# New step lists for the middle images, the mask ahead of the scores of the last queries' maxima, and MLP weights prepared in steps of the last iterations

**Profiler page.** One profiled execution on the slowest core, in us unless ns is written; L12 is line 12 of the kernel. 1 busy time (PEld: TensorE's weight loads), 2 busy tenths in 40 slices (PEclk: granted clock), 3 DMA queues, 4 the chain that ended last, 5 costly groups with the idle time before them and its releaser, 6 DMA issues.

```text
span 1684.7 us, 38169 instructions
## 1 busy us (share of the span) xinstructions
PE 1602.5 (95%) x14471; PEld 1350.1 (80%) x14471; DVE 1415.4 (84%) x2865; ACT 937.8 (56%) x1715; POOL 901.0 (53%) x1434
## 2 busy tenths in 40 slices
PE   4799999999999999999999998759999999999998
PEld 4688788878878878878887886448999999999997
DVE  4678888888888888888888887549999999999997
ACT  2466677677667667667766766433344334434343
POOL 5567767776776776777677676302222222222222
PEclk8999999999999999999999999769999999999999
DMA  4324324333343442433433332301211111121111
GB/s 140 101 80 131 118 91 121 114 108 105 118 120 96 126 119 86 129 113 100 115 115 112 101 108 86 81 28 53 63 57 61 60 61 60 57 63 58 60 57 48
DMA packets 139612, 152.52 MB, mean 91 GB/s; under 512 B 19238, under 2 KB 134566, under 8 KB 139430
## 3 DMA queue, kind: packets, MB, share of 16 engines
q1 hardware_dynamic: 139430, 150.08, 30.0%
HBM read 51.32 MB, written 34.01 MB: 51 GB/s over the span
## 4 chain that ended last, share of the span: by engine, by line
PE 89%; DVE 6%; issue 1%; ACT 1%; POOL 1%; DMA 0%; SPq 0%; POOLq 0%; DVEq 0%
PE banks L64 14%; PE banks L66 13%; PE banks L65 13%; PE banks L1571 10%; PE banks L1192 9%; PE banks L1244 9%; PE banks L1222 8%; PE banks L1195 4%; DVE maxima L878 4%; PE banks L1579 3%; PE banks L1256 2%; PE banks L1156 1%; PE banks L1267 1%; PE banks L1561 1%; DMA w_in<-in_w_mlp 0%
## 5 line engine op out<-in xcount | busy, mean ns | idle before, releaser
L64 PE MATMUL banks<-rounded 128*128 128x324 f32 (+3 forms) x1510 | 529.6, 351 | 16.4 <-POOL rounded L59 11.7
L878 DVE TENSOR_REDUCE maxima<-banks 128x2 f32<-128x648 f32 (+2 forms) x448 | 382.5, 854 | 133.6 <-PE banks L1195 128.8
L66 PE MATMUL banks<-rounded 128*128 128x324 f32 (+3 forms) x1510 | 480.4, 318 | 0.0
L65 PE MATMUL banks<-rounded 128*128 128x324 f32 (+3 forms) x1510 | 479.2, 317 | 0.0
L1075 ACT ACTIVATE probs<-banks 128x648 f32<-128x648 f32 (+2 forms) x512 | 336.7, 658 | 182.1 <-PE banks L1222 176.5
L753 POOL TENSOR_SCALAR_AFFINE_SELECT probs<-probs 128x256 f32<-128x256 f32 (+2 forms) x512 | 237.3, 472 | 207.6 <-ACT probs L1075 207.6
L64 PEld LDWEIGHTS banks<-rounded 128*128 128x128 f32 (+1 forms) x1510 | 272.9, 181 | 55.8 <-issue 20.6
L65 PEld LDWEIGHTS banks<-rounded 128*128 128x128 f32 (+1 forms) x1510 | 273.9, 181 | 13.8
L66 PEld LDWEIGHTS banks<-rounded 128*128 128x128 f32 (+1 forms) x1510 | 271.2, 180 | 14.2
L1192 PE MATMUL banks<-kst,qst 96*128 96x324 bf16 (+2 forms) x1536 | 246.0, 251 | 22.0 <-DVE maxima L878 18.9
L1420 POOL TENSOR_TENSOR probs<-probs 128x64 f32<-128x64 f32 x81 | 24.0, 296 | 421.2 <-DVE probs L1480 421.2
(11 more groups left out here) (112 smaller groups left out, 2770.7 us busy)
## 6 DMA issues: line engine op xcount, KB each, us to landing
qst<-parts SPq DMA_DIRECT2D x192, 162.0 KB, 2.9
kst<-parts SPq DMA_DIRECT2D x192, 162.0 KB, 2.7
early<-in_xT SPq DMA_DIRECT2D x32, 588.0 KB, 4.3
early<-xq_dram SPq DMA_DIRECT2D x81, 128.0 KB, 2.0
probs<-h_dram SPq DMA_DIRECT2D x81, 128.0 KB, 2.2
out_rows<-probs SPq DMA_DIRECT2D x81, 128.0 KB, 1.7
h_dram<-h_rows SPq DMA_DIRECT2D x32, 256.0 KB
xq_dram<-x_n SPq DMA_DIRECT2D x32, 256.0 KB
```

Of the source, the lines that this page charges most:

```text
L64: pe.matmul(dst, a[0], b[0], start=start, stop=False)
L65: pe.matmul(dst, a[0], b[1], start=False, stop=False)
L66: return pe.matmul(dst, a[1], b[0], start=False, stop=stop)
L878: dve.tensor_reduce(maxima[half][0:rows, c, h:h + nh].rearrange("p (a h) -> p a h", a=2), src, AX.X, ALU.max).then_inc(maxp_free, 1)
```

**Timings so far.**

| | before |
|---|---|
| median of 3 runs | 1686.41 us (1684.88 to 1689.87) |
| profiled execution: own time, span | 1686.46 us, 1684.7 us |
| granted clock, mean | 0.978 |
| PE busy, share of the span | 1602.5 us, 95% |
| DVE busy | 1415.4 us, 84% |
| ACT busy | 937.8 us, 56% |
| POOL busy | 901.0 us, 53% |
| PE busy in 600 to 1000 us (images in the middle) | 396.04 of 400 us |
| PE busy in 1100 to 1120 us (between the phases) | 8.52 of 20 us |
| PE busy in 1250 to 1600 us (MLP tiles) | 350.00 of 350 us |

**Reference program.**

```python
h = tok(x, W, b)                                  # 32 x 196 x 256, from patches of 768
h = concatenate([h, txt], axis=1)                 # 32 x 324 x 256
n = layernorm(h)
q, k, v = split_heads(n @ Wq + bq), split_heads(n @ Wk + bk), split_heads(n @ Wv + bv)   # 16 heads of 16
att = softmax(where(tril, q @ k.T / sqrt(16), -inf))
h = h + merge_heads(att @ v) @ Wo + bo
def fp4_linear(x, w):                             # blocks of 16 along the last dimension
    return fp4_quant_dequant(x) @ fp4_quant_dequant(w).T
n = layernorm(h)
h = h + fp4_linear(silu(fp4_linear(n, w_gate)) * fp4_linear(n, w_up), w_down)            # 704 wide
```

**Patch.** Three parts: the order of the steps in the five main lists; the mask's matmul comes first in each bank for `c == 2` (queries 196 to 323) and starts the group there; and the six pieces of the MLP's weights are steps `mlp turn` of the last two iterations of the first phase (their tiles and semaphores move to `Shared`), instead of a loop ahead of the second phase.

```diff
 PE_STEPS = [
-    ("max", 2, 6, 2), ("tok", 2), ("max", 2, 2, 2), ("tok", 2), ("max", 2, 0, 2), ("tok", 1), ("attend", 1, 0),
-    ("exp", 2, 0), ("max", 1, 4, 4), ("xnT", 0), ("xnT", 1), ("exp", 2, 1), ("attend", 1, 1), ("tok", 1),
-    ("max", 2, 4, 2), ("tok", 1), ("exp", 3, 2), ("tok", 1), ("attend", 1, 2), ("max", 1, 0, 4), ("exp", 3, 1),
-    ("qk", 0), ("max", 0, 0, 8), ("tok", 1), ("exp", 2, 3), ("qk", 1), ("exp", 3, 0), ("max", 0, 8, 8), ("neg", 0),
-    ("qk", 2), ("exp", 2, 2), ("max", 2, 14, 2), ("tok", 1), ("qk", 3), ("max", 2, 10, 2), ("exp", 3, 3),
-    ("attend", 2, 0), ("attend", 2, 1), ("attend", 2, 2), ("max", 2, 8, 2), ("tok", 1), ("attend", 3, 0),
-    ("attend", 3, 1), ("attend", 3, 2), ("v", 0), ("exp", 0, 1), ("max", 1, 12, 4), ("turn", 0), ("exp", 0, 3),
-    ("turn", 1), ("tok", 1), ("exp", 0, 0), ("max", 1, 8, 4), ("turn", 2), ("exp", 0, 2), ("v", 1),
-    ("max", 2, 12, 2), ("turnback", 0), ("exp", 1, 0), ("turnback", 1), ("attend", 0, 0), ("attend", 0, 1),
-    ("attend", 0, 2), ("v", 2), ("exp", 1, 1), ("neg", 1), ("proj", 0), ("exp", 1, 3), ("proj", 1), ("exp", 1, 2),
+    ("max", 2, 2, 2), ("max", 2, 0, 2), ("attend", 1, 0), ("xnT", 0), ("tok", 2), ("max", 2, 6, 2),
+    ("attend", 1, 1), ("attend", 1, 2), ("xnT", 1), ("exp", 2, 0), ("max", 1, 4, 4), ("tok", 2), ("exp", 2, 1),
+    ("tok", 1), ("max", 2, 4, 2), ("tok", 1), ("exp", 3, 2), ("tok", 1), ("max", 1, 0, 4), ("exp", 3, 1),
+    ("tok", 2), ("max", 0, 0, 8), ("qk", 0), ("tok", 1), ("exp", 2, 3), ("tok", 1), ("max", 0, 8, 8), ("neg", 0),
+    ("exp", 2, 2), ("qk", 1), ("qk", 2), ("exp", 3, 0), ("max", 2, 14, 2), ("attend", 2, 0), ("attend", 2, 1),
+    ("attend", 2, 2), ("tok", 1), ("exp", 3, 3), ("max", 2, 10, 2), ("qk", 3), ("attend", 3, 0), ("attend", 3, 1),
+    ("attend", 3, 2), ("max", 2, 8, 2), ("exp", 0, 1), ("turn", 0), ("turn", 1), ("exp", 0, 0), ("max", 1, 12, 4),
+    ("turn", 2), ("exp", 0, 3), ("v", 0), ("exp", 0, 2), ("max", 1, 8, 4), ("turnback", 0), ("turnback", 1),
+    ("attend", 0, 0), ("exp", 1, 0), ("max", 2, 12, 2), ("v", 1), ("exp", 1, 1), ("attend", 0, 1), ("attend", 0, 2),
+    ("proj", 0), ("neg", 1), ("exp", 1, 2), ("v", 2), ("proj", 1), ("exp", 1, 3),
 ]
...
 PE_LAST = [
...
-     ("turn", 1), ("turn", 2), ("turnback", 0), ("turnback", 1), ("proj", 0), ("proj", 1)],
+     ("turn", 1), ("turn", 2), ("mlp turn", 0), ("turnback", 0), ("turnback", 1), ("mlp turn", 1), ("proj", 0),
+     ("proj", 1), ("mlp turn", 2), ("mlp turn", 3), ("mlp turn", 4), ("mlp turn", 5)],
     [],
 ]
...
 DVE_STEPS = [
-    ("max", 2, 6, 2), ("max", 2, 2, 2), ("max", 2, 0, 2), ("x2 stats",), ("max", 1, 4, 4), ("xnT", 0), ("w", 0),
...
+    ("max", 2, 2, 2), ("x2 stats",), ("max", 2, 0, 2), ("max", 2, 6, 2), ("xnT", 0), ("xnT", 1), ("max", 1, 4, 4),
...
 DVE_LAST = [
...
-     ("turnback", 0), ("turnback", 1), ("proj", 0), ("proj", 1)],
-    [("x2 stats",), ("x2 scale",), ("x2 y",), ("x2 t",), ("x2 q",)],
+     ("mlp turn", 0), ("turnback", 0), ("turnback", 1), ("mlp turn", 1), ("proj", 0), ("proj", 1)],
+    [("x2 stats",), ("mlp turn", 2), ("mlp turn", 3), ("x2 scale",), ("x2 y",), ("mlp turn", 4), ("x2 t",),
+     ("x2 q",), ("mlp turn", 5)],
 ]
...
 ACT_LAST = [
...
-     ("turnback", 0), ("turnback", 1)],
-    [("x2 norm",), ("x2 sq",)],
+     ("mlp turn", 0), ("turnback", 0), ("turnback", 1), ("mlp turn", 1)],
+    [("mlp turn", 2), ("mlp turn", 3), ("x2 norm",), ("mlp turn", 4), ("x2 sq",), ("mlp turn", 5)],
 ]
...
                 rows = w - q0
+                mask_first = c == NC - 1
+
+                def mask(a):
+                    return pe.matmul(maxp[0:rows, a, 0:per * w].rearrange("p (h w) -> p h w", w=w)[:, :, q0:w],
+                                     identb[0:rows, 0:rows],
+                                     mask_qk[0:rows, 0:rows].unsqueeze(1).to_broadcast([rows, per, rows]),
+                                     start=mask_first, stop=not mask_first, skip_group_check=True)
+
                 for a in range(2):
+                    if mask_first:
+                        mask(a)
                     for x in range(per):
                         h = h0_ + a * per + x
-                        pe.matmul(maxp[0:rows, a, x * w:(x + 1) * w], qst[other][0:ROWS, h, q0:w],
-                                  kst[other][0:ROWS, h, 0:w], start=x == 0, stop=False, skip_group_check=True)
-
-                    ins = pe.matmul(maxp[0:rows, a, 0:per * w].rearrange("p (h w) -> p h w", w=w)[:, :, q0:w],
-                                    identb[0:rows, 0:rows],
-                                    mask_qk[0:rows, 0:rows].unsqueeze(1).to_broadcast([rows, per, rows]),
-                                    start=False, stop=True, skip_group_check=True)
+                        ins = pe.matmul(maxp[0:rows, a, x * w:(x + 1) * w], qst[other][0:ROWS, h, q0:w],
+                                        kst[other][0:ROWS, h, 0:w], start=x == 0 and not mask_first,
+                                        stop=x == per - 1 and mask_first, skip_group_check=True)
+                    if not mask_first:
+                        ins = mask(a)
                 ins.then_inc(maxp_ready, 1)
...
+            def mlp_turn(m):
+                i, j = divmod(m, 2)
+                if m == 0:
+                    pe.wait_ge(expp_free, claims[EXPP])
+                    pe.wait_ge(h0_done, NI)
+                elif m == 1:
+                    pe.wait_ge(maxp_free, claims[MAXP])
+                else:
+                    pe.wait_ge(shared.w_kept, m - 1)
+                pe.wait_ge(shared.weights_in[i], 32 if i == 2 else 16)
+                room, src = shared.w_room[j], shared.w_nat[i]
...
+                ins.then_inc(shared.w_turned, 1)
```

More of the change, by code:

```diff
@@ L189 @@
 DVE_STEPS = [
-    ("max", 2, 6, 2), ("max", 2, 2, 2), ("max", 2, 0, 2), ("x2 stats",), ("max", 1, 4, 4), ("xnT", 0), ("w", 0),
[L191 to L195, removed]
+    ("max", 2, 2, 2), ("x2 stats",), ("max", 2, 0, 2), ("max", 2, 6, 2), ("xnT", 0), ("xnT", 1), ("max", 1, 4, 4),
+    ("w", 0), ("w", 1), ("w", 2), ("max", 2, 4, 2), ("w", 3), ("w", 4), ("w", 5), ("max", 1, 0, 4), ("w", 6),
+    ("w", 7), ("max", 0, 0, 8), ("x2 scale",), ("x2 y",), ("w", 8), ("max", 0, 8, 8), ("x2 t",), ("max", 2, 14, 2),
+    ("max", 2, 10, 2), ("patches",), ("x2 q",), ("max", 2, 8, 2), ("turn", 0), ("turn", 1), ("max", 1, 12, 4),
+    ("turn", 2), ("v", 0), ("max", 1, 8, 4), ("turnback", 0), ("turnback", 1), ("max", 2, 12, 2), ("v", 1), ("h0",),
+    ("proj", 0), ("v", 2), ("proj", 1),
 ]
@@ L218 @@
 ACT_STEPS = [
[L219 to L223, removed]
+    ("xnT", 0), ("xnT", 1), ("exp", 2, 0), ("exp", 2, 1), ("exp", 3, 2), ("x2 norm",), ("exp", 3, 1),
+    ("attend", 1, 2), ("qk", 0), ("exp", 2, 3), ("neg", 0), ("exp", 2, 2), ("x2 sq",), ("qk", 1), ("exp", 3, 0),
+    ("qk", 2), ("exp", 3, 3), ("attend", 2, 2), ("qk", 3), ("attend", 3, 2), ("exp", 0, 1), ("part 1", 0),
+    ("exp", 0, 0), ("part 1", 1), ("exp", 0, 3), ("exp", 0, 2), ("turnback", 0), ("turnback", 1), ("exp", 1, 0),
+    ("attend", 0, 2), ("exp", 1, 1), ("neg", 1), ("exp", 1, 2), ("xn",), ("exp", 1, 3),
 ]
@@ L244 @@
 POOL_STEPS = [
[L245 to L248, removed]
+    ("x2 root",), ("h0b",), ("exp", 2, 0), ("exp", 2, 1), ("exp", 3, 2), ("exp", 3, 1), ("neg", 0), ("exp", 2, 3),
+    ("exp", 2, 2), ("rest", 0), ("exp", 3, 0), ("exp", 3, 3), ("rest", 1), ("last", 0), ("exp", 0, 1),
+    ("exp", 0, 0), ("last", 1), ("exp", 0, 3), ("exp", 0, 2), ("x2 out",), ("neg", 1), ("exp", 1, 0), ("exp", 1, 1),
+    ("root",), ("patches lo",), ("exp", 1, 2), ("exp", 1, 3),
 ]
@@ L267 @@
 SP_STEPS = [
-    ("piece in",), ("patches in",), ("neg out", 0), ("text",), ("stack", 0, 0), ("stack", 0, 2), ("stack", 1, 0),
-    ("stack", 1, 2), ("stack", 2, 2), ("stack", 2, 0), ("neg out", 1), ("piece out",), ("h1 store",), ("x2 store",),
+    ("piece in",), ("patches in",), ("text",), ("neg out", 0), ("stack", 0, 0), ("stack", 0, 2), ("stack", 2, 0),
+    ("stack", 1, 0), ("stack", 2, 2), ("stack", 1, 2), ("piece out",), ("x2 store",), ("neg out", 1), ("h1 store",),
 ]
@@ L304, in active @@
         return k.it < 0
-    if kind == "mlp weights":
+    if kind in ("mlp weights", "mlp turn"):
         return True
@@ L436, in __init__ @@
         self.xq = [early.take(D) for _ in range(2)]
+        rounded, banks = Carver(self.rounded), Carver(self.banks)
+        self.wgu_hi, self.wgu_lo = (rounded.take(KD, 2 * FF) for _ in range(2))
+        self.wd_hi, self.wd_lo = (rounded.take(len(KH), D) for _ in range(2))
+        self.turn_h, self.gu = banks.take(2 * BANK), banks.take(3 * BANK)
+        self.w_turned, self.w_hi_done, self.w_kept = sem("w_turned"), sem("w_hi_done"), sem("w_kept")
+        half = FF // 2
+        self.w_last = FF - (len(KH) - 1) * P
+        self.w_room = room = (self.gu, self.turn_h)
+        self.w_out = [[(room[j][:, 0:2 * BANK].rearrange("p (a n) -> p a n", a=2)[:, :, 0:half],
```

(75 more changed lines are left out.)

**After the run.** Change in run time: +0.80%.

| | before | after |
|---|---|---|
| median | 1686.44 us (1684.88 to 1690.01, 5 runs) | 1700.48 us (1696.14 to 1706.04, 5 runs) |
| ratio to before, 95% interval | | 1.0080 (1.0061 to 1.0099) |
| profiled execution: own time, span | 1686.46, 1684.7 us | 1706.04, 1704.3 us |
| granted clock, mean | 0.978 | 0.971 |
| PE busy in 100 to 600 us, in 600 to 1000 us | 494.71, 396.04 us | 486.08, 388.87 us |

The change makes the kernel 0.8% slower. The profiled execution of after is the slowest of its five, 5.6 us above the median, so lengths are taken from stretches of it, not from its total.

A forecast was written before the change was run, and what follows sets the result against it. TensorE was taken to bound both phases, losing time in the middle images only where maxima steps wait for VectorE to empty the one buffer. 1686.4 + 12 + 6 - 6 - 6 = 1692.4 us, range 1674 to 1706 us.

The forecast's parts named there:

- Two maxima steps side by side: Start of each middle iteration: roughly 1.05 us lost instead of 0.66, +0.4 us an image, +12 us over 30 iterations.
- The tighter spacings further on: Fewer chunks between some later maxima and exponentials leave holes on TensorE: 0.2 us an image, +6 us.
- The mask ahead: Maxima steps end in the longer 324-column matmul, hiding the next fp32 weight load: 0.2 us an image, -6 us.
- The weights' steps give 6 us: Between the phases, most MLP weight work falls into waits of the last normalisation chain; projection slips about 1 us: -6 us.
- the multiplication by 30 equal iterations: Main lists: per-image costs taken over 30 iterations, +12 us for the pair, +6 for spacings, -6 for the mask.
- The way to the other side: Spacings cost nothing, fewer bf16/fp32 switches save 0.3 us an image: 1677 us; chance of faster by over 0.3%: 0.34.

**Why the prediction was right, and where it missed.**

**The main cause** of the measured 14 us is the new order of the main lists. With the new lists as the only difference (mask behind the scores and the weights' steps in both) the kernel took 1704.08 instead of 1678.79 us: 25 us lost. The weights' steps alone took the kernel from 1687.86 to 1678.79 us, 9 us gained, and the mask ahead of the scores gave some 2 us, which the intervals do not separate from nothing. 25 - 9 - 2 is the measured 14 us. Two thirds of the 25 us (17.0) are lost in the 28 equal iterations of the middle, most of it in the one wait between two maxima steps side by side.

**Two maxima steps side by side cost 0.4 us an image net: right.** The prediction read that a step may start 1.15 us after the last mask of the step before, that two such waits of 0.33 us stood in each image, and that the new pair would lose 1.05 us once. In the changed kernel TensorE has nothing to do for 1.08 us once an image. The pair put into the kernel before, in place of one of its waits of 0.33 us, made an iteration 0.71 us longer (32.27 to 32.98) and the kernel 20 us slower, against 1.05 - 0.33 = 0.72 us foreseen.

**The tighter spacings further on cost 0.2 us an image: in keeping, not isolated.** With the lists alone changed an iteration grew from 32.27 to 32.87 us. That is 0.60 us, and 0.42 of it are the pair's 1.08 us less the two waits of 0.33 us. No run separates the other 0.18 us by place.

**The mask ahead saves 0.2 us an image by hiding a weight load: right in sign, too large.** It took an iteration from 32.87 to 32.73 us with the new lists and from 32.27 to 32.21 with the old. In the old lists two of these steps are followed, two chunks later, by a wait for VectorE: PE's waits in 900 us rose from 9.3 to 12.2 us. Time saved right ahead of a wait is handed to the wait. The time of the kernel did not move (1678.79 and 1679.48 us), although 30 times 0.06 is 1.8 us. The profiles show a loss ahead of the main lists: with the mask ahead iteration 2 began at 77.74 instead of 75.21 us, and the granted clock, 1.00 there with the mask behind, was 0.66 from 65 to 70 us. In the changed kernel iteration 2 began at 80.34 us, with 0.68 and 0.64 from 65 to 75 us. These are single executions, and of two more kernels with the mask ahead one began it at 78.03 us with such a fall and one, without a fall, at 76.02 us, so what this costs in the median stays open.

**The weights' steps give 6 us: right, too small.** They gave 9.1 us by the medians. In the profile with these steps alone the first tile began at 1114.59 us where it was 1122.01. It waited there for the last normalisation and for GpSimd's clearing behind it (1114.03), not for the weights.

**The step that failed is the multiplication by 30 equal iterations.** The prediction had 12 us for the pair, 6 for the spacings and -6 for the mask in the main lists, 12 us in all. The 28 iterations in the middle of the changed kernel took 0.46 us more each, 13 us: right. But the main lists also serve the first iteration behind the starting lists and the last one that embeds nothing, and there they lose more. With the lists as the only difference, iteration 2 took 4.8 us more (from 75.98 to 113.74 us against 75.21 to 108.17) and iteration 31 took 2.6 us more: 7.4 us for two iterations that the sum, at 0.6 us for the pair and the spacings, had at 1.2.

In both of them TensorE waited longer and its clock fell, which it did in neither with the old lists. In iteration 2 the pair waited 0.9 us, and the attend step close to the front waited 1.2 us for GpSimd's masking, which still followed the starting order. The clock, at full level from 75 to 85 us in all four profiles with the old lists, had means of 0.89, 0.50, 0.77 and 0.66 from 80 to 85 us in the four with the new ones. In iteration 31 the embedding chunks that lie between the new lists' first seven maxima steps are not there. Five waits of 0.4 to 1.0 us stand among those steps (1034 to 1044 us of the changed kernel, together 3.2 us; the old order has four in its whole iteration, together 2.4 us), and the clock was 0.50 from 1043 to 1048 us, in the last of them and behind it. With the lists as the only difference the clock was short of full by 0.13, 0.50 and 0.05 in the three stretches of 5 us from 75 to 90 us, and by 0.34 from 1044 to 1049 us. By an estimate from these numbers that is up to 5.1 of the 7.4 us. That the waits brought the clock down, and that the missing chunks brought the waits of iteration 31, is argued from the order of events. No run took them apart.

Summed anew from what was measured, 28 iterations give 12.9 us, the two at the ends 7.4 and the weights' steps -9.1: 11.2 us against 14.0 measured. The late start of iteration 2 in the changed kernel's profile may be part of the rest, and its five executions lie between 1696 and 1706 us. The likeliest time of 1692 us was 8.5 us low. That the measured time lies inside the range (1674 to 1706 us) is partly luck: the ends cost some 6 us more than foreseen, and the weights' steps gave 3 us more.

**The way to the other side** (spacings that cost nothing and 0.3 us an image saved by fewer switches, 1677 us) asked for an iteration shorter than 32.27 us. It was 32.73.

**What to carry to other kernels.**

Where an engine runs at 99% of a stretch, the price of a new order is read from the release of its single buffers: take the distance from the last write of one use to the first of the next, and subtract what the new order puts between. Then price the list apart in every iteration that it serves, the first behind a starting list and the last ones with steps missing above all, and look at the granted clock there: in the changed kernel it fell in these two iterations and in none between them. When a test moves a step on another engine, look at what that engine's step releases: moving VectorE's statistics by two steps cost 2.1 us an iteration, ten times what the test was to measure.

**What the runs showed of the hardware.**

- A VectorE multiplication of 128x8 (`w_scale`) took 0.17 us alone and 1.55 us when a GpSimd addition of 128x768 had started 0.30 us earlier; both ended together (608.28 and 608.25 us). The Trainium skill, "SBUF — State Buffer", section "Who interferes with whom", says that GpSimd and a one-input VectorE operation in a two-port mode exclude each other for the whole instruction, in favour of the one that came first. The trace agrees in the order and in the end times; it does not show the mode.
- The granted clock fell to its low level (1.2 GHz) in iteration 2 of the new lists with the mask behind the scores, in the second of two waits of 0.93 and 1.17 us, whose ends are 1.7 us apart. It was 0.87 from 75 to 80 us, where PE was busy for 2.90 of 5 us, and 0.50 in the next 5 us, in which PE was busy throughout. The middle iterations, with one wait of 0.93 us in 32.9 us, stayed at 1.00. Two short waits close together are not enough by themselves: in iteration 31 of the old lists two waits of 0.93 us ended 1.5 us apart, PE was busy for 3.14 of 5 us around them, and the clock stayed at 1.00 there and in the next 5 us. The Trainium skill, "TensorE: Matmul & The Clock Gate", section "What's actually happening", describes a gate set by how busy the array has been lately, with half rate as the state of rest. The trace agrees in that the fall stands at the end of a stretch with little work. Which such stretch brings one, these runs do not settle.
- The iteration behind the main lists (32), whose list of steps is the same in every kernel, took from 32.2 us (old lists with the mask ahead) to 37.5 us (the changed kernel, whose clock was 0.50 from 1075 to 1090 us). What decides it was not tried; it is why single spans near the end say little here.
